# Audio tower kernel: convolution computed channels by tokens, attention as probabilities times normalised rows, with new instruction orders

## What was changed

- Loads: batch norm's parameters come by themselves, twice over (128 partitions); the `part` block comes in three pieces; the row parameters come to one partition and are spread to 128 by a product with ones.
- Convolution: `kq` is the stationary operand and the output is channels by 248 tokens, in groups of rows (0), (1), (2, 3). ScalarE applies batch norm as it copies, and TensorE transposes the result to tokens by channels (`h_T`). The products with the diagonals of batch norm (`inv`, `shift`) go. Layer norm reads h out of PSUM.
- Attention: the values are no longer computed. `attend` multiplies the probabilities by the normalised rows, `project` multiplies the result by the value-and-projection matrix.
- `centre_in` is VectorE's (was ScalarE's), `residual` VectorE's (was GpSimd's), the copies of zT, keys and attention are divided between VectorE and ScalarE. Four of the six sums of products in the FFN are GpSimd's.
- All lists of order and the bank lists are new; `nth` gives the place of a signal in its semaphore's order. Fillers: 24 at the start and 12 later (22 before).

```diff
+GROUPS = ((0,), (1,), (2, 3))
+DIRECT = (3,)
...
-            sp.dma_start(chan[:], by_chan).then_inc(s_chan, 16)
             load_x(0)
+            sp.dma_start(bn_sb[0:C, :], by_chan[0:C, A_BN:A_ALL]).then_inc(s_bn, 16)
+            sp.dma_start(bn_sb[C:2 * C, :], by_chan[0:C, A_BN:A_ALL]).then_inc(s_bn, 16)
             load_x(1)
+            sp.dma_start(row_one[:], by_row_in.unsqueeze(0)).then_inc(s_one, 16)
             load_x(2)
-            sp.dma_start(rowp[:], by_row_in.partition_broadcast(128)).then_inc(s_row, 16)
-            load_x(3)
...
+            load_x(3)
...
-            combine_broadcast(0); combine_broadcast(1); combine_broadcast(2); store(0); store(2); store(1); store(3)
+            combine_broadcast(0); combine_broadcast(1); combine_broadcast(2); store(0); store(1); store(2); store(3)
...
+            def conv(g, warm=0):
+                for k in range(TAPS):
+                    for i, b in enumerate(GROUPS[g]):
+                        last = nc.tensor.matmul(ps[C * i:C * i + C, 0:SEQ], kq[:, k, :], xs[:, b, k:k + SEQ],
+                                                start=(k == 0), stop=(k == TAPS - 1))
+            def h_T(g, warm=0):
+                for j in range(NJ):
+                    last = nc.tensor.transpose(ps[0:T, j * PG[g]:(j + 1) * PG[g]], hT[g][:, j, :], id_sb[0:PG[g], 0:PG[g]])
...
-            def attend(b, warm=0):
-                for j in range(NJ):
-                    for k in range(NJ):
-                        last = nc.tensor.matmul(ps[0:T, 2 * j * C:2 * (j + 1) * C], pT[b][:, k, j * T:(j + 1) * T],
-                                                v[b][:, k, :], start=(k == 0), stop=(k == NJ - 1))
+            def attend(b, j, warm=0):
+                wait_drained(pe, f"pT{NJ * b + j}")
+                for k in range(NJ):
+                    last = nc.tensor.matmul(ps[C * k:C * k + C, 0:T], zneg[b][:, k, :], pT[b][:, k, j * T:(j + 1) * T],
+                                            start=True, stop=True)
+            def project(b, j, warm=0):
+                wait_drained(pe, f"az{NJ * b + j}")
+                fills(nc.tensor.matmul(ps[0:T, 0:2 * C], az[b][:, j, :], vW[:].rearrange("p i c -> p (i c)"),
+                                       start=True, stop=True), f"at{NJ * b + j}")
...
+            def conv_out(g):
+                drains(nc.scalar.activation(hT[g][:].rearrange("c j p -> c p j"), src, ACT.Identity,
+                                            scale=bn_p[0:PG[g], :], bias=bn_s[0:PG[g], :]), f"conv{g}")
...
+            def residual(b):   
+                nc.vector.tensor_tensor(hb[b][:], src, by_row(ln2b, NJ), ALU.add).then_inc(s_hb, 1)
...
             def centre_in(b):  
+                nc.vector.tensor_tensor(centred[0][b][:], by_tile(mv[LN_IN][b][:, :, 0], C), src, ALU.subtract
+                                        ).then_inc(s_cin, 1)
...
+            conv(0); row_spread(); h_T(0, warm=2); qkv_weights(); conv(1); value_weights(warm=1); attn_weights()
+            h_T(1); z_T(0, warm=2); conv(2); keys(0); h_T(2, warm=1); scores(0); z_T(1); keys(1, warm=4)
+            prob_T(1, warm=1); scores(1); z_T(2); prob_T(0); attend(0, 1); keys(2); attend(0, 0); project(0, 1)
+            prob_T(3); project(0, 0); prob_T(2); scores(2); attend(1, 1); z_T(3); attend(1, 0); project(1, 1); keys(3)
+            prob_T(5); project(1, 0); prob_T(4); scores(3); attend(2, 1); attend(2, 0); project(2, 1, warm=1)
+            project(2, 0); prob_T(6); x_T(0); prob_T(7); attend(3, 0); w1(2); w1(0); w1(6); gate(0); attend(3, 1)
+            project(3, 0); x_T(2); x_T(1); project(3, 1); w2(0); w1(4); w1(10); w1(13); w1(12); comb_T(0); w1(9)
+            gate(1); w1(11); w2(6); w2(5); w2(1); comb_T(1); x_T(3); w1(14); gate(2); w1(16); w1(8); w1(15); w2(2)
+            comb_T(2); w2(8); w2(4); w2_last(1); w2_last(2); w2_last(0); w1(18); w1(20); w1(22); w2(9); w2(10)
+            w2_last(3); out_all(0); out_all(1); out_all(2); out_first(3); out_last(3)
...
+            add_products(4); weigh(10); weigh_last(3); finish_half(0); finish_half(1); finish(0); finish_half(2)
+            finish(1); finish(2); finish(3)
```

More of the change, by code:

```diff
@@ L28 @@
 STEP_OF = [s for s in range(STEPS) for _ in ROWS_OF[s]]
+GROUP_OF = [g for b in range(NB) for g in range(len(GROUPS)) if b in GROUPS[g]]
+PG = [C * len(rows) for rows in GROUPS]
 NT = [n * NJ for n in STEP_ROWS]
@@ L38, with nth @@
 HANKEL = SEQ + NJ - 1
-XH = ROWS // NJ
 HANKEL_ROWS = 112
 BANKS = [
[L46 to L54, removed]
-]
+    "conv0 h0 conv2 h2 pT3 az3 at3 w1_5 w1_26 w1_22 y5 w1_37".split(),
+    ("rows conv1 h1 zT1 k1_0 s3 k2_1 pT2 zT3 k3_0 s6 xT0 w1_4 gate0_0 xT1 w1_8 cT0 gate1_1 xT3 w1_32 y2 w1_44 "
+     "last3").split(),
+    "qkvT vW k0_1 s1 k1_1 s2 s5 pT4 az4 at4 w1_13 w1_21 w1_23 y1 w1_33 cT2 y4 last0 w1_40 out3".split(),
+    "kkW zT0 k0_0 s0 zT2 k2_0 s4 k3_1 s7 pT6 az6 w1_0 at6 w1_25 w1_29 w1_30 y8 y9 out1".split(),
+    "pT1 az1 at1 pT5 az5 at5 w1_12 w1_9 w1_24 gate1_0 w1_28 w1_31 last1 w1_36".split(),
+    "pT0 az0 at0 pT7 w1_1 xT2 w1_20 w1_19 y6 last2 w1_41 y10 out0".split(),
+    "az2 at2 gate0_1 y0 gate2_1 w1_16".split(),
+    "az7 at7 w1_27 w1_18 cT1 gate2_0 w1_17 w1_45 out2".split(),
+]
+ORDER = {
[23 rows of a table added]
+}
+def nth(kind, *key):
+    return ORDER[kind].split().index(".".join(str(k) for k in key)) + 1
 def in_bank(step):
@@ L63, with drains_until @@
 USE = {name: (bank, k + 1) for bank, names in enumerate(BANKS) for k, name in enumerate(names)}
+def drains_until(bank, k):
+    return sum(name[0] != "h" for name in BANKS[bank][:k])
 P_ID, P_KQ, P_B1, P_B2, P_WG, P_ID2, P_ALL = np.cumsum([0, 128, TAPS * C, 2 * E, PAIRS, E, C]).tolist()
@@ L102, in audio_tower @@
         proj_sb = chan[0:C, A_PROJ:A_BN]
-        bn_bias, bn_beta, bn_mean, bn_var = (chan[:, A_BN + i:A_BN + i + 1] for i in range(4))
+        bn_sb = sb("bn_sb", [128, 4])
+        bn_bias, bn_beta, bn_mean, bn_var = (bn_sb[:, i:i + 1] for i in range(4))
+        row_one = sb("row_one", [1, R_ALL])
         rowp = sb("rowp", [128, R_ALL])
@@ L112, in audio_tower @@
         kq = sb("kq", [CIN, TAPS, C], BF16)
[L113 to L120, removed]
+        half = sb("half", [128, 2])
+        ones = sb("ones", [1, 128])
+        bn_v = sb("bn_v", [128, 1])
+        bn_t = sb("bn_t", [128, 1])
+        bn_p = sb("bn_p", [128, 1])
+        bn_s = sb("bn_s", [128, 1])
         ln_add = sb("ln_add", [C, 1])
@@ L137, in audio_tower @@
         x_in = sb("x_in", [CIN, NB, ROWS])
-        xs = sb("xs", [CIN, NB, NJ, XH], BF16)
-        h = [sb(f"h{b}", [T, NJ, C]) for b in range(NB)]
+        xs = sb("xs", [CIN, NB, ROWS], BF16)
+        hT = [sb(f"hT{g}", [PG[g], NJ, T]) for g in range(len(GROUPS))]
         hb = [sb(f"hb{b}", [T, NJ, C]) for b in range(NB)]
@@ L162, in audio_tower @@
         o_sb = [sb(f"o{b}", [T, NJ, C]) for b in range(NB)]
-        o_half = [sb(f"o_half{b}", [T, NJ, C]) for b in range(ROWS_OF[-1][0])]
+        o_half = {b: sb(f"o_half{b}", [T, NJ, C]) for b in range(NB) if b not in DIRECT}
         gt, oh1, oh2, c1, c2, m8 = (
@@ L172, in audio_tower @@
         prod = [sb(f"prod{i}", [128, N[i // PAIRS]]) for i in range(STEPS * PAIRS)]
-        total = [sb(f"total{b}", [128, SEQ]) for b in range(ROWS_OF[-1][0])]
+        total = {b: sb(f"total{b}", [128, SEQ]) for b in range(NB) if b not in DIRECT}
         acc = [sb(f"acc{i}", [128, N[i // 2]]) for i in range(STEPS * 2)]
@@ L190, in audio_tower @@
         s_bnv = sem("bn_variance_ready")
+        s_bnt = sem("bn_offset_ready")
         s_bnp = sem("bn_powers_ready")
-        s_bns = sem("bn_shift_chain")
-        s_diag = sem("bn_diagonals_ready")
-        s_ctr = [[sem(f"ln{i}_centred{b}") for b in range(NB)] for i in range(3)]
+        s_bns = sem("bn_shift_ready")
         s_proj = sem("projection_centred_chain")
@@ L198, in audio_tower @@
         s_lnw = sem("ln_matrix_chain")
-        s_kk = sem("keys_ready")
         s_vw = sem("value_matrix_ready")
[L201 to L205, removed]
+        s_sign = sem("signs_ready")
+        s_st = sem("stats_ready")
+        s_ag = sem("moments_ready")
+        s_cin = sem("input_rows_centred")
+        s_cffn = sem("ffn_rows_centred")
+        s_vin = sem("variance_ready")
+        s_pow = sem("rstd_ready")
+        s_z = [sem(f"z_ready{b}") for b in range(NB)]
         s_xn = sem("xn_ready")
         s_hb = sem("hb_ready")
-        s_z = sem("z_ready")
         s_exp = sem("exp_ready")
@@ L258, in first_layer, with h_rows @@
             return f"w1_{2 * (SLOTS * s + slot - k) + e2}", slice(256 * k, 256 * k + N[s])
-        def moment(i, b, j):
-            return mv[i][b][:, j, 0:1], rstd[i][b][:, j:j + 1]
+        def h_rows(b, j):
+            first = j * PG[GROUP_OF[b]] + C * GROUPS[GROUP_OF[b]].index(b)
+            return product(f"h{GROUP_OF[b]}")[0:T, first:first + C]
         out_rows = out.rearrange("b (p j) d -> b p j d", j=NJ)
@@ L319, in free @@
                 bank, k = USE[name]
```

(155 more changed lines are left out.)

259 lines of the change are left out of this document (119 added, 140 removed), and 23 rows, old and new, of the table ORDER.

## The program it belongs to

```python
# x (32, 250, 128); C = 64, SEQ = 248, 8 experts with 256 hidden units, top 2
y = conv1d(sign(x), sign(kernel))                # 3 taps, 128 -> 64 channels, valid
h = (y + bias - mean) * rsqrt(var + 1e-3) + beta
# attention on the normalised rows, one head of 64
q, k, v = split((layernorm(norm(h)) * g1 + b1) @ qkv_w + qkv_b)
p = softmax(q @ k.T + rel_bias) * scale
h = h + layernorm((p @ v) @ proj_w + proj_b) * g2 + b2
# mixture of experts on the normalised rows
xn = norm(h); top2 of (xn @ Wg.T + bg); combine = softmax of the two scores
h = h + sum_e combine_e * (relu(xn @ W1[e].T + b1[e]) @ W2[e].T + b2[e])
```

## Where the time went without the edit

| | |
|---|---|
| time, median of 3 runs | 65.5 us (64.81 to 65.75) |
| the profiled execution | 65.13 us, span 63.3 us on its slowest core |
| spans of the 8 cores | 61.9 to 63.3 us, granted clock 0.986 to 1.0 |
| TensorE busy | 56.1 us, 89% of the span |
| VectorE busy | 47.2 us, 75% |
| ScalarE busy | 31.4 us, 50% |
| GpSimd busy | 12.7 us, 20% |

### One profiled run, no edit

How to read it: one execution, slowest core, us unless ns; L and a number is a source line. 1 busy time by engine, 2 the same in 40 slices (tenths; PEclk the granted TensorE clock), 3 DMA queues, 4 the chain that set the end, 5 groups by cost and what they waited for, 6 DMA issues and landing times.

```text
span 63.3 us, 1459 instructions; the slowest of 8 cores (61.9 to 63.3 us)
## 1 busy us (share of the span) xinstructions
PE 56.1 (89%) x431; PEld 37.1 (59%) x431; DVE 47.2 (75%) x228; ACT 31.4 (50%) x101; POOL 12.7 (20%) x25
## 2 busy tenths in 40 slices
PE   5999799799999989999999999997999999999000
PEld 3778688657688769966554665532643552658000
DVE  0095799949376998999799899985899767989200
ACT  2601372599999895499975577800485000000000
POOL 2030079650003538351200000000000000270000
PEclk9999999999999999999999999999999999999996
DMA  0788879100000000000000013320099898000310
GB/s 0 219 160 198 206 158 319 57 5 10 0 5 0 0 0 0 10 0 0 0 0 0 10 29 106 127 68 12 16 261 142 220 226 138 6 0 0 83 46 2
DMA packets 4269, 4.49 MB, mean 71 GB/s; under 512 B 633, under 2 KB 4134, under 8 KB 4262
## 3 DMA queue, kind: packets, MB, share of 16 engines
q1 hardware_dynamic: 3910, 4.13, 27.8%
q10 hardware_dynamic: 352, 0.27, 1.4%
HBM read 4.11 MB, written 0.29 MB: 69 GB/s over the span
## 4 chain that ended last, share of the span: by engine, by line
PE 36%; DMA 31%; DVE 12%; SPq 5%; issue 4%; ACT 3%; DVEq 0%
DMA cbc<-c_dram 15%; PE bank L463 10%; DMA c_dram<-cT 8%; DMA x_in<-in_x 8%; PE bank L419 7%; PE bank L477 5%; PE bank L401 4%; SPq L279 4%; PE bank L390 3%; PE bank L408 2%; DVE prod L936 2%; PE bank L314 2%; DVE prod L928 2%; DVE bn L747 2%; PE bank L392 1%
## 5 line engine op out<-in xcount | busy, mean ns | idle before, releaser
L463 PE MATMUL bank<-xT,w_sb 64*128 64x248 f32 (+1 forms) x96 | 15.2, 454 | 0.0
L615 ACT ACTIVATE hid<-bank,part 128x248 f32<-128x248 f32 (+1 forms) x26 | 12.7, 533 | 4.6 <-PE bank L463 4.5
L477 PE MATMUL bank<-hid,w_sb 128*64 128x248 f32 (+1 forms) x104 | 14.5, 425 | 0.1
L919 DVE TENSOR_SCALAR hid<-bank,part 128x248 f32<-128x248 f32 (+1 forms) x22 | 11.7, 561 | 0.8 <-PE bank L463 0.6
L641 POOL TENSOR_TENSOR rstd<-vin,half 124x2 f32<-124x2 f32 x12 | 8.4, 707 | 16.2 <-DVE vin L766 8.6
L477 PEld LDWEIGHTS bank<-hid,w_sb 128*64 128x64 f32 x104 | 7.0, 137 | 6.7 <-issue 2.5
L463 PEld LDWEIGHTS bank<-xT,w_sb 64*128 64x128 f32 x96 | 8.6, 186 | 3.3 <-issue 1.0
L314 PE MATMUL bank<-const-bfloat16-1.0 128*128 128x256 bf16 x46 | 8.6, 322 | 0.8 <-PEq L1037 0.8
L314 PEld LDWEIGHTS bank<-const-bfloat16-1.0 128*128 128x128 bf16 x46 | 5.2, 116 | 2.7 <-issue 1.1
L671 POOL TENSOR_TENSOR total<-acc,prod 128x248 f32<-128x248 f32 x2 | 1.5, 740 | 25.0 <-DVE acc L951 24.6
L928 DVE SCALAR_TENSOR_TENSOR prod<-bank,part,cbc 128x248 f32<-128x248 f32 (+1 forms) x9 | 5.0, 559 | 0.9 <-DMA cbc<-c_dram 0.4
(11 more groups left out here) (99 smaller groups left out, 74.9 us busy)
## 6 DMA issues: line engine op xcount, KB each, us to landing
cbc<-c_dram SPq DMA_DIRECT2D x8, 124.0 KB, 4.3
cbc<-c_dram SPq DMA_DIRECT2D x4, 248.0 KB, 5.1
w_sb<-in_w1T SPq DMA_DIRECT2D x4, 128.0 KB, 4.2
w_sb<-in_w2T SPq DMA_DIRECT2D x1, 512.0 KB, 5.1
x_in<-in_x SPq DMA_DIRECT2D x4, 125.0 KB, 4.9
out<-o SPq DMA_DIRECT2D x4, 56.0 KB
part<-in_by_part ACTq DMA_DIRECT2D x1, 206.0 KB, 2.9
rowp<-in_by_row SPq DMA_DIRECT2D x1, 116.5 KB, 5.3
```

The lines of the kernel that those rows point to most:

```text
L463: last = nc.tensor.matmul(product(name)[:, cols], w1_sb[half_rows(e2), slot, :], xT[s][half_rows(e2), :], start=True, stop=True)
L477: last = nc.tensor.matmul(ps[C * e2:C * e2 + C, 0:cols.stop - cols.start], w2_sb[:, 2 * pair + e2, k, :], hid[2 * (SLOTS * s + slot) + e2] ...
L615: last = nc.scalar.activation(hid[2 * (SLOTS * s + slot) + e2][:], product(name)[:, cols], ACT.Relu, bias=b1_sb[:, unit:unit + 1])
L919: last = nc.vector.tensor_scalar(hid[2 * (SLOTS * s + slot) + e2][:], product(name)[:, cols], b1_sb[:, unit:unit + 1], 0.0, ALU.add, ALU.max)
```

## On the chip

Run time went up by 18.0%.

| | before | after |
|---|---|---|
| time, median | 65.34 us | 77.03 us (76.77 to 78.32) |
| ratio after to before | | 1.180, 95% interval 1.166 to 1.194 |
| the profiled execution | 65.13 us, span 63.3 us | 76.77 us, span 75.0 us |
| granted clock of the 8 cores | 0.986 to 1.0 | 0.839 to 0.921 |
| TensorE busy on the slowest core | 56.1 us | 65.3 us |

A forecast was written before the change was run, and what follows sets the result against it. TensorE and VectorE were taken to share the front, with VectorE holding it to about half of what TensorE frees. 65.5 - 1.5 (front) - 0.5 (FFN) + 0.5 (tail) = 64.0 us, between 61.8 and 66.4 us.

The forecast's parts named there:

- ten fillers: Front half, TensorE: 46 filler products become 36, at about 0.11 us each another 1.1 us saved.
- The FFN is only reordered: Behind the front, to 57 us: TensorE runs nearly without a gap on FFN work that the change only reorders.
- gets 3 us less: Front half: attention, projection for values, shift products and fillers together leave TensorE some 3 us less work.
- The saving of 1.1 us from attention and projection together: Front, TensorE: attention 2.4 us less in all, the new projection in place of the values plus 1.3 us.
- VectorE as the limit of the front: Front: VectorE, with 3.5 us more work, holds the gain to about half of what TensorE frees, 1.5 us.
- the worst case of 67.2 us: VectorE fills the front wholly, FFN starts 1.5 us later, with the tail it ends at 67.2 us; slower had chance 0.15.
- the five I counted: FFN: VectorE loses five relus, which ScalarE takes, and four sums.
- the 0.5 us that the FFN was to give: FFN: perhaps 0.5 us gained through ScalarE taking relus from VectorE.
- The tail was to cost 0.5 us: End of the kernel: row 0's two output additions and its store now stand among the last, giving back 0.5 us.

The follow-up runs named there:

- the early fillers: The changed kernel with 26 fillers for 24 at the start and 18 for 5 behind, all ahead of 12 us: 70.21, 70.23, 74.1 and 79.78 us.

## Looking back

### Why the prediction was wrong

The forecast was 64.0 us, within 61.8 to 66.4; the kernel took 77.0.

**The step that failed is one the sum did not have: the clock.** The sum priced everything by durations from a trace at full clock and counted ten fillers (products that only keep TensorE busy) fewer as 1.1 us of TensorE saved. On the slowest core TensorE had less to do from 6 to 10 us, 2.7 us busy with 19 instructions, where the same core of the kernel before had 4.0 us and 43. Then its granted clock fell from 1.00 to 0.50, 2.4 to 1.2 GHz, and stayed there until about 31 us. The first product of the FFN moved from 25.4 to 34.2 us. Fifteen fillers more ahead of 12 us kept the clock up there on 30 of 32 cores; the two runs of four in which all eight held it took 70.2 us: 6.8 us of the 11.7 lost. This is the main cause of the measured outcome. The Trainium skill, page "TensorE: Matmul & The Clock Gate", Part 1, says that the low clock is the default and that recent activity releases it. The runs with fillers agree: with 80 fillers instead of 36 the clock of a core traced was 1.00 from 6 to 24 us. The busy column alone does not show that activity: in the changed kernel TensorE was recorded busy 6.00 of 6 us twice running, from 18 to 30 us, and the clock stayed at 0.50.

**"The FFN is only reordered" was the second miss.** The prediction took the new order of the FFN as free. It puts the gate of rows 1 and 2 behind more first-layer work, and three 496-column second-layer products ahead of the transposition of their combine matrix. That transposition comes 15.6 us behind the first FFN product, 12.9 us in the kernel before. The write to DRAM and the broadcast take about 11 us from there (42.6 to 53.5 us with the early fillers in), and all that TensorE had left in its order needed VectorE to have weighed those products. It stood idle for 2.9 us. With that broadcast left out, constant weights in its place and the early fillers in, the kernel took 66.0 to 66.3 us, 4.1 us less; the kernel before gained nothing from the same edit. Of the 4.1 us, 2.4 us is the wait itself (median span of cores at a clock of 0.98 or more, 66.3 to 63.9 us). The other 1.7 us is the clock once more: behind the idle stretch it fell to 0.50 on two of the seven traced cores that had held it in front, and cores with that mean clock, 0.970 to 0.975, took 68.0 us and set the time. The diff showed both lists, and the rows showed nothing of the broadcast's length; I read neither for this.

**TensorE "gets 3 us less": attention did not.** The values are no longer computed and a projection is. I priced a row of the new attention at 0.5 us and its projection at 0.56 us, against 1.11 us for attention and 0.22 us for the values before. At full clock they took 0.72 us (two pieces of four instructions, 0.36 us each) and 0.67 us (0.41 and 0.26 us): 1.39 us a row where 1.33 us had been. The saving of 1.1 us from attention and projection together was nothing. The rate was taken from eight instructions of 248 columns running on; pieces of four instructions of 124 columns, with other work between them, do not reach it. The Trainium skill, page "TensorE: Matmul & The Clock Gate", Part 3, says that products placed in different column groups of the array run concurrently. The second layer agrees (0.124 us for 248 columns, where the attention before, with a stationary operand of 124 columns, took 0.139 us for 128); the new attention, at 0.09 us for 124 columns, shows less of it.

**VectorE as the limit of the front did not show.** The forecast let VectorE's added work hold the front to 1.5 us of gain, and the worst case of 67.2 us had VectorE fill the front wholly. At the fallen clock it was busy 2.9 to 3.7 us of 6, and with the clock held 4.6 to 5.6; the chain of waits in front of the FFN ran through TensorE almost alone. Over the whole kernel it was busy 2.2 us less, for it gave nine relus to ScalarE (22 before, 13 after), not the five I counted. With the clock held the FFN started 1.6 us later than in the kernel before (27.0 against 25.4 us), not 1.5 us earlier. That is the shift that the worst case had, 1.5 us, but not by its cause; how much of it is the longer path of a row and how much the added fillers was not separated. The 67.2 us do not follow from their own terms either: 65.5 + 1.5 + 0.5 is 67.5, or 67.0 with the 0.5 us that the FFN was to give. That gain of the FFN was not measured by itself.

**The tail was to cost 0.5 us; it went the other way.** From the last weighing to the end of the span took 4.2 us in the changed kernel and 5.5 us before.

In sum, 77.0 = 65.3 before, plus 6.8 for the clock in front, plus 4.1 for the late combine matrix (1.7 of it by the clock), plus a remainder of 0.8, in which the later start of the FFN and the shorter tail lie. No experiment priced the remainder, and the times come from different chips; the median spans of cores at a clock of 0.98 or more, 63.9 us with that broadcast left out and 62.8 us for the kernel before on the same chip, put it at 1.1.

Not settled: why the fall lasted 10 to 24 us here, with TensorE recorded busy 6.00 of 6 us, while the kernel before, without its 22 later fillers, fell to 0.50 as well, had its clock back after 4 to 7 us, and took 64.8 us in the one run made. Nor is it settled which part of the thin stretch starts the fall: the wait for input ahead of the first convolution, or the sparse work behind it.

### What to carry to other kernels

Before counting a thinner stretch of TensorE as a gain, look at the clock column of the stretches ahead of it: durations taken at full clock hold only if the new order keeps the clock, and fillers go ahead of a wait, in a bank that nobody waits for. An idle stretch late in the kernel can cost its own length and then the clock's fall behind it. For every transfer with a long round trip, find in the new order where its source is produced and where the engine runs out of work that doesn't need it; here about 12 us had to be covered, 11 of them the round trip, and 9 were. A rate read from a long run of wide instructions isn't the price of short pieces.

### What the runs showed of the hardware

- A TensorE stretch recorded busy 6.00 of 6 us stayed at a granted clock of 0.50: from 18 to 30 us on the slowest core of the changed kernel. Full in the busy column is no sign of a clock about to rise.
- The cores of one run differ though they run one program: the changed kernel's spans went from 68.0 us at 0.921 to 75.0 us at 0.841 in one execution, and from 66.0 us at 0.996 to 76.5 us at 0.798 in another.
- An idle stretch of TensorE of 2.2 and 3.1 us near 52 us was followed by a fall to 0.50 on two cores; on five others stretches of 1.6 to 2.9 us were not. With the stretch filled no core stood at the clock that such a fall leaves.
- With the fillers at 0.11 us each, 49 of them between 6 and 20 us cost about 2 us more than 18 ahead of 12 us did (72.4 against 70.2 us, on different chips).
- A fall of the clock for 4 to 7 us cost the kernel before nothing that could be measured (64.8 against 65.1 us, one run).
